# Queries and keys turned one after the other in one PSUM bank, and the freed bank given to the output product and the layer norm

**Profiler page.** The page is one execution under the profiler, slowest core; times in us unless marked ns, Lnnn a source line. Parts: engine busy times, 40 slices in busy tenths (PEclk is TensorE's granted clock), DMA queues, the critical chain, the costliest instruction groups (busy, mean ns, idle before and its releaser), DMA issues. The chain is left out here.

```text
span 2317.0 us, 54663 instructions
## 1 busy us (share of the span) xinstructions
PE 1963.2 (85%) x18114; PEld 1514.6 (65%) x18114; DVE 1580.4 (68%) x2298; ACT 1577.6 (68%) x3136; POOL 1457.7 (63%) x2211
## 2 busy tenths in 40 slices
PE   3999987888888888888888888888888888888885
PEld 2777765666666666666666666666666666666663
DVE  4777756677767767676767767676767767676762
ACT  3666656776767777676767777676767777676762
POOL 3232328776767767676767767676767767676760
PEclk9999999999999999999999999999999999999997
DMA  3000000111111111111111111111111111111111
GB/s 86 8 4 7 4 8 23 34 31 31 29 35 44 28 30 29 31 38 38 29 32 28 28 48 29 31 29 29 38 41 28 28 30 29 49 29 30 29 26 27
DMA packets 153855, 69.87 MB, mean 30 GB/s; under 512 B 39605, under 2 KB 152771, under 8 KB 153795
## 3 DMA queue, kind: packets, MB, share of 16 engines
q1 hardware_dynamic: 153794, 69.17, 11.9%
HBM read 19.77 MB, written 1.05 MB: 9 GB/s over the span
## 5 line engine op out<-in xcount | busy, mean ns | idle before, releaser
L488 POOL TENSOR_TENSOR arena<-arena,rn 128x512 f32<-128x512 f32 x384 | 393.0, 1045 | 25.5
L466 POOL TENSOR_TENSOR arena<-arena 128x512 f32<-128x512 f32 x192 | 245.2, 1277 | 244.7 <-DVE arena L859 244.6
L614 ACT ACTIVATE arena<-PS 128x512 f32<-128x512 f32 x384 | 217.9, 594 | 199.4 <-PE PS L1021 191.2
L457 POOL TENSOR_TENSOR arena<-arena,rinv 128x512 f32<-128x512 f32 x192 | 200.5, 1044 | 241.3 <-DVE rinv L847 241.3
L857 DVE TENSOR_TENSOR arena<-PS,rot 128x1024 f32<-128x1024 f32 x192 | 235.2, 1225 | 107.5 <-ACT arena L614 68.8
L467 POOL TENSOR_TENSOR arena<-arena 128x512 f32<-128x512 f32 x192 | 243.8, 1270 | 0.0
L1055 PE MATMUL PS<-ident,arena 128*128 128x128 f32 x1536 | 213.8, 277 | 28.3 <-POOL arena L488 24.7
L1110 PE MATMUL PS<-pT,arena 128*64 128x160 f32 (+1 forms) x3072 | 231.6, 293 | 4.0 <-DMA pT<-pc 4.0
L859 DVE TENSOR_TENSOR arena<-PS,rot 128x1024 f32<-128x1024 f32 x192 | 233.2, 1215 | 0.0
L861 DVE TENSOR_REDUCE ss<-arena 128x16 f32<-128x1024 f32 x192 | 232.2, 1209 | 0.0
L1110 PEld LDWEIGHTS PS<-pT,arena 128*64 128x64 f32 x3072 | 184.9, 137 | 48.7 <-issue 44.2
(11 more groups left out here) (147 smaller groups left out, 4725.3 us busy)
## 6 DMA issues: line engine op xcount, KB each, us to landing
pT<-pc SPq DMA_DIRECT2D x1152, 32.0 KB, 1.9
w_raw<-in_L_ffn_Wqkv SPq DMA_DIRECT2D x56, 192.0 KB, 2.6
pT<-pc SPq DMA_DIRECT2D x576, 16.0 KB, 1.8
wo<-in_L_ffn_Wo SPq DMA_DIRECT2D x6, 512.0 KB, 3.7
w<-in_L_ffn_W SPq DMA_DIRECT2D x6, 341.0 KB, 3.3
sk<-xT SPq DMA_DIRECT2D x2, 512.0 KB, 6.3
result<-x_tok SPq DMA_DIRECT2D x4, 256.0 KB, 2.8
x_tok<-in_L_attn_x SPq DMA_DIRECT2D x1, 896.0 KB, 5.5
```

The costliest lines, as they stand in the source:

```text
L457: pool.tensor_tensor(p2, p2, rinv[:, k, :].unsqueeze(2).to_broadcast([P, TT * HG, 2 * WIN]), ALU.mult).then_inc(S["pn_set"], 1)
L466: pool.tensor_tensor(s4[:, :, 0:hd], s4[:, :, 0:hd], r4[:, :, hd:DH], ALU.add)
L488: pool.tensor_tensor(dst, src, norm.to_broadcast([P, TT, HG, DH]), ALU.mult).then_inc(S["qn_set"], 1)
L614: act.activation(sq[:, t * 512:(t + 1) * 512], PS[:, t, :], ACT.Square).then_inc(S["sq_set"], 1)
```

**Starting point.**

| | before |
|---|---|
| median of three runs | 2322.07 us |
| profiled execution | 2318.85 us (span 2317.0 us) |
| PE busy | 1963.2 us, 85% of the span |
| DVE busy | 1580.4 us, 68% |
| ACT busy | 1577.6 us, 68% |
| POOL busy | 1457.7 us, 63% |
| granted TensorE clock, mean | 0.989 |
| 800 to 1200 us | PE 342.83, DVE 280.37, ACT 287.69, POOL 280.63 us busy |

**Reference program.**

```python
def attn_layer(x, Wqkv, qs, ksc, Wo):              # 16 heads of 64
    q, k, v = split_heads(x @ Wqkv)
    q, k = l2norm(q) * qs, l2norm(k) * ksc
    q = q * cos * scale + rotate_half(q) * sin * scale
    k = k * cos / scale + rotate_half(k) * sin / scale
    return local_attention(q, k, v) @ Wo           # windows of 32, each sees itself and the one before

def ffn_layer(x, g, bln, W1, b1, W2, b2):
    xn = layer_norm(x) * g + bln
    a, gate = split(xn @ W1 + b1)                  # 341 + 341 columns
    return a * gelu(gate) @ W2 + b2

for i in range(6):
    x = attn_layer(shift_tokens(x), ...) + x
    x = ffn_layer(shift_tokens(x), ...) + x
return x + global_attention(xn) + ...
```

**Modification.** The turned queries and the turned keys now share bank 3: PE turns the queries, ACT copies them out, PE then turns the keys into the same bank, ACT copies them out. Bank 4, so freed, is `FA`: the output product, the centring and the variance of the layer norm. Bank 7 (`FB`) keeps the two products of the feed-forward. The output product is written as two halves, which stand next to each other at the end of the body, and no longer waits for the new state (`f_new`) of the sequence before; the first gate product does. The mask product of the scores is issued ahead of the wait for the copies of queries and keys. In ACT's slots the exponential now stands ahead of the copy of the attention's output. The steps of every engine are written as functions that are called in the order of before, apart from what is named here.

```diff
+VLAG = 3
+AHEAD = 1
+FA, FB = 4, 7
 # PE
-                            wait(pe, free, done(i, g, 2))
-                            for a in range(PR):
-                                for t in range(TT):
-                                    c = (t * 2 + q) * GC + a * P
-                                    last = pe.transpose(PS[:, 3 + q, a * N + t * P:a * N + (t + 1) * P], qn[:, k, c:c + P], ident[:, :])
+            def turn(i, g, q):
+                if not live(i):
+                    return
+                pe.wait_ge(S["qn_set"], 2 * done(i, g) - 1 + q)
+                if q == 0:
+                    wait(pe, "kz_set", done(i, g, 1))
+                else:
+                    pe.wait_ge(S["qT_set"], done(i, g))
+                for a in range(PR):
+                    for t in range(TT):
+                        c = (t * 2 + q) * GC + a * P
+                        last = pe.transpose(PS[:, 3, a * N + t * P:a * N + (t + 1) * P], qn[:, g % 2, c:c + P], ident[:, :])
+                last.then_inc(S[("tq_mm", "tk_mm")[q]], 1)
...
+            def scores(i, g):
...
+                wait(pe, "sub_set", done(i, g, 1))
+                pe.matmul(PS[:, 5, :], ident_bf[:, :], mask_bf[:, :], start=True, stop=False, skip_group_check=True)
+                pe.wait_ge(S["qT_set"], done(i, g))
+                pe.wait_ge(S["kz_set"], done(i, g))
...
-                        pe.wait_ge(S["o_set"], 4 * i)
-                        pe.wait_ge(S["ld_wo"], 16 * ((i - 1 >> 3) + 1))
-                        pe.wait_ge(S["f_new"], START + i - 1)
-                        for c in range(2 * NG):
-                            last = pe.matmul(PS[:, 7, 0:N], wo[:, c, :], oT[:, 1 - parity, c, :], start=(c == 0), stop=(c == 2 * NG - 1))
-                        last.then_inc(S["f_y"], 1)
+            def project_out(f, p, half):
+                if not live(f):
+                    return
+                if half == 0:
+                    pe.wait_ge(S["o_set"], NG * f + 2)
+                    pe.wait_ge(S["ld_wo"], 16 * ((f >> 3) + 1))
+                    wait(pe, "f_xm", f)
+                else:
+                    pe.wait_ge(S["o_set"], NG * f + 4)
+                for c in range(NG * half, NG * half + NG):
+                    last = pe.matmul(PS[:, FA, 0:N], wo[:, c, :], oT[:, p, c, :], start=(c == 0), stop=(c == 2 * NG - 1))
+                if half:
+                    last.then_inc(S["f_y"], 1)
...
+            def gates(f):
+                if not live(f):
+                    return
+                pe.wait_ge(S["f_xn"], f + 1)
+                pe.wait_ge(S["ld_w1"], 16 * ((f >> 3) + 1))
+                pe.wait_ge(S["f_new"], START + f)
+                hidden(f, (0, 1), 1, "f_gm")
...
 # ACT: keys out of bank 3
-                        kt = PS[:, 4, :].rearrange("p (a n) -> p a n", a=PR)
+                kt = PS[:, 3, :].rearrange("p (a n) -> p a n", a=PR)
...
 # the order of one slot (g = 3), PE
+                project(i, 3, p)
+                values(i, 3, p)
+                turn(i, 2, 0)
+                turn(i, 2, 1)
+                turn_probs(i, 1)
+                last_linear(i - 2)
+                scores(i, 2)
+                contract(i - 2)
+                weigh(i, 0, p)
+                project_out(i - 1, 1 - p, 0)
+                project_out(i - 1, 1 - p, 1)
...
 # the order of one slot (g = 3), ACT
+                exponentials(i, 1)
+                take_outputs(i - 1, 3, 1 - p)
+                squares(i, 3)
+                take_values(i, 3, p)
+                take_queries(i, 2)
+                take_keys_T(i, 2)
+                take_probs(i, 1)
+                guess_norms(i, 3)
```

More of the change, by code:

```diff
@@ L220, in sweep @@
         def sweep(eng, body):
-            for i in range(4):
+            for i in range(-1, 4):
                 body(i, i % 2)
-            with eng.Fori(4, ITERS, 2) as i:
+            with eng.Fori(4, ITERS - 2 * AHEAD, 2) as i:
                 body(i, 0)
                 body(i + 1, 1)
-            for i in range(ITERS, ITERS + 2):
+            for i in range(ITERS - 2 * AHEAD, ITERS + 2):
                 body(i, i % 2)
@@ L335, in place @@
                     sp.dma_start(pT[d0:d0 + n, k, slab, :], pc[r:r + n, k, w, :]).then_inc(S[f"moved{k}"], 16)
-            def iteration(i, l, slot):
+            for i in range(ITERS):
+                l, b = i // B, i % B
                 for g in range(NG):
-                    if live(unit(i, g, 2)[0]):
-                        place(i, g)
-                if l is not None:
-                    sp.wait_ge(S["split_lo"], B + i + 1)
[L343 to L357, removed]
+                    place(i, g)
+                    if l and (b, g) == (0, 2):
+                        sp.wait_ge(S["f_y"], B * l)
+                        load_wo(l)
+                    if l and (b, g) == (1, 1):
+                        sp.wait_ge(S["f_am"], 2 * B * l)
+                        load_w1(l)
+                        sp.wait_ge(S["f_y2"], B * l)
+                        load_w2(l)
+                if i + B + 2 < (DEPTH + 1) * B:
+                    sp.wait_ge(S["split_lo"], B + i + 1)
+                    load_piece((i + B + 2) // B % DEPTH, b + 2 & (B - 1), i % 2)
             o_t = out.rearrange("b (t p) d -> p (b t) d", p=P)
@@ L445, in trail_state @@
                                    ALU.subtract).then_inc(S["xl_set"], 1)
[L447 to L496, removed]
@@ new lines, in apply_norms @@
+            def apply_norms(i, g, q):
+                if not live(i):
+                    return
+                k = g % 2
+                pool.wait_ge(S["add_set"], done(i, g))
+                pool.wait_ge(S["rn_set"], done(i, g))
+                wait(pool, ("tq_mm", "tk_mm")[q], done(i, g, 2))
+                dst, src = (a[:, k, :].rearrange("p (t u n) -> p t u n", t=TT, u=2)[:, :, q].rearrange("p t (h d) -> p t h d", d=DH)
+                            for a in (qn, t1))
+                norm = rn[:, k, :].rearrange("p (t u h) -> p t u h", t=TT, u=2)[:, :, q].unsqueeze(3)
+                pool.tensor_tensor(dst, src, norm.to_broadcast([P, TT, HG, DH]), ALU.mult).then_inc(S["qn_set"], 1)
@@ new lines, in body @@
+            def body(i, p):
+                normalise_probs(i - 1, 2)
+                rotate(i, 0)
+                inverse_norms(i, 0)
+                apply_norms(i, 0, 0)
+                apply_norms(i, 0, 1)
+                normalise_probs(i - 1, 3)
+                rotate(i, 1)
+                inverse_norms(i, 1)
+                apply_norms(i, 1, 0)
+                apply_norms(i, 1, 1)
+                split_weight(i, p)
+                normalise_probs(i, 0)
+                rotate(i, 2)
+                inverse_norms(i, 2)
+                apply_norms(i, 2, 0)
+                apply_norms(i, 2, 1)
+                split_state(i + 1, 1 - p)
+                normalise_probs(i, 1)
+                rotate(i, 3)
+                inverse_norms(i, 3)
+                apply_norms(i, 3, 0)
+                apply_norms(i, 3, 1)
@@ L575, in _, with lead_state @@
             g_body(B, 0)
-            def lead_state(i, slot):
-                b = i & (B - 1)
-                act.activation(xh[:, slot, :], sk[:, bass.ds(b, 1), 0:N].squeeze(1), ACT.Copy).then_inc(S["xh_set"], 1)
+            def lead_state(i, p):
+                if not live(i):
+                    return
+                wait(act, "s_qk", TT * done(i, 0, 5))
+                wait(act, "s_v", done(i, 0, 5))
+                act.wait_ge(S["f_new"], START + i + 1 - B)
+                act.activation(xh[:, p, :], sk[:, bass.ds(i & (B - 1), 1), 0:N].squeeze(1), ACT.Copy).then_inc(S["xh_set"], 1)
@@ new lines, in lead_weight, with squares @@
+            def lead_weight(i, p):
+                if not live(i):
+                    return
+                c0 = (((i >> 3) + 1) & 1) * QKV + (i & 7) * PIECE
+                act.wait_ge(S[f"ld_raw{p}"], 16 * ((i >> 1) + B // 2 + 1))
+                act.activation(wh_flat[:, bass.ds(c0, PIECE)], w_raw[:, p * PIECE:(p + 1) * PIECE], ACT.Copy).then_inc(S["split_hi"], 1)
+            def squares(i, g):
+                if not live(i):
+                    return
+                wait(act, "ss_set", done(i, g, 1))
+                for t in range(TT):
+                    act.wait_ge(S["s_qk"], TT * (done(i, g) - 1) + t + 1)
+                    act.activation(sq[:, t * 512:(t + 1) * 512], PS[:, t, :], ACT.Square).then_inc(S["sq_set"], 1)
@@ new lines, in take_values, with guess_norms @@
+            def take_values(i, g, p):
+                if not live(i):
+                    return
+                act.wait_ge(S["s_v"], done(i, g))
+                wait(act, "o_mm", done(i, g, 8))
+                act.activation(v[:, p, g].rearrange("p t n -> p (t n)"), PS[:, 2, :], ACT.Copy).then_inc(S["v_set"], 1)
+            def guess_norms(i, g):
+                if not live(i):
+                    return
+                k, n = g % 2, done(i, g)
```

(257 more changed lines are left out.)

357 lines of the change are left out of this document (122 added, 235 removed).

**Outcome.** The edit cost 3.4% of the run time.

The kernel after the change takes 2402.56 us (median of four runs, 2400.48 to 2403.05), against 2322.05 us before in the same comparison: 1.0343 times the time, 95% interval 1.0325 to 1.0361. It is slower by 80.5 us.

A forecast was written before the change was run, and what follows sets the result against it. PE, busy 343 of 400 us, was taken to set the pace; 1.4 to 2.2 us in each of 48 iterations gave 2322 + 85 - 3, about 2400 us, expected between 2340 and 2450 us.

The forecast's parts named there:

- The chain through the shared bank: Between PE and ACT in each slot: keys' turn waits for the 0.62 us query copy, scores start 0.7 us later.
- Which slots keep the delay: Waits of about 1.0 us for xn and output copy swallow slots 1 and 2; slots 0, 3 keep 0.7 us.
- way to the other side: Delayed keys fit into existing waits, earlier exponential shortens the probabilities' chain, separate bank saves: about 2310 us; faster, chance 0.10.
- The exponential ahead of the output copy: On ACT: pushes the output copy back by about 0.5 us, spending part of the room in PE's waits.
- the room that it spends: PE's waits of about 1.0 us for xn in slot 1 and for the output copy in slot 3.
- The gain of the separate bank: Output product on PE: it lost only 3.6 us in all waiting for the new state; 3 us taken off.

**Why the time came out at 2402.56 us, as forecast, and which steps missed.**

An iteration is one sequence in one layer, and its slots 0 to 3 are its four groups of heads. The forecast was 2400 us, from 1.4 to 2.2 us in each of 48 iterations; measured were 2402.56 us against 2322.05, or 80.5 us more.

**The main cause is the shared bank of the turned queries and keys, together with ACT's exponential put ahead of the output copy.** Put back one by one they show it, each as a ratio to the kernel before: with neither 1.0045, with the new order alone 1.0071, with the shared bank alone 1.0178, with both 1.0343. So the order alone costs 0.26%, the sharing alone 1.33%, and both 2.98%, of which 1.39% (about 32 us) appear only when they meet. The freed bank goes with the sharing in these figures. The 0.26% of the order alone are falls of TensorE's clock, nine of some 0.75 us; without a fall the iteration takes 40.29 us with either order.

**The chain through the shared bank: right.** The prediction said that the keys' turn must wait for the query copy, and that the scores then start 0.7 us later. In slot 3 the stretch from the query turn to the scores grew from 2.87 to 3.51 us, 0.64 us. PE waits 0.91 us for the query copy, and in slot 1, where ACT is late, 1.77 and 1.69 us in turn. The Trainium skill says in "PSUM — Partial Sum Buffer", in "Summary: rules for kernel authors", that while a matmul runs PSUM should be read in a different bank, or at least in a different quadrant. This kernel reads and writes one bank in turn instead, tied by semaphores, and its trace shows the price: PE waits 0.91 us, ACT 0.81, PE 0.29. That it is the chain's length which counts, and not PE's standing still, a run shows that turned the probabilities inside the gap: in slot 3, where they are ready, PE's wait ahead of the keys' turn fell from 0.91 to 0.27 us, that ahead of the scores rose from 0.29 to 0.73 us, and the stretch from the query turn to the scores still took 3.51 us. Where the probabilities were not ready they held the keys up, and the time rose to 2444.93 us.

**Which slots keep the delay: half wrong.** The prediction let the delays of slots 1 and 2 vanish in PE's waits for xn and for the output copy, and let slots 0 and 3 keep 0.7 us each. Against the kernel before, slot 0 grew by 0.68 us and slot 1 by 0.11, as said; but slot 2 grew by 0.39 and slot 3 by only 0.26. The sum of the last two, 0.65, is what was forecast for slot 3 alone. And slot 3's part isn't the bank's: with the bank shared and ACT's old order the slot takes 14.02 us, less than the 14.20 before. Left out of the sum were two more waits with room in them: PE waited 2.1 us an iteration for the normalised probabilities, which the prediction named only in its way to the other side, and 0.5 us for the gated hidden values, and both are gone after the change. By the sharing alone the ordinary iteration grows only from 40.30 to 40.78 us, 0.48 us where at least 1.4 were forecast.

**The exponential ahead of the output copy: seen, and much too small.** The prediction gave it 0.5 us, once, as a part of the room that it spends. With the bank shared it costs 0.76 us an iteration (40.78 to 41.54). In slot 3 PE waits 1.43 us for the output copy instead of 0.91; with the old order put back in that slot alone it fell from 14.46 to 14.02 us and the kernel to 2374.50 us. In slot 1 ACT stands idle 0.29 us until the scores' subtraction is done, and makes the output copy after the exponential and no longer in that gap: the slot is 0.36 us longer than with the old order (10.08 against 9.72). With two banks the same order leaves the ordinary iteration at 40.29 us, where an earlier exponential shortens PE's wait for the probabilities from 2.0 to 1.4 us an iteration. With one bank that wait is already at zero, and nothing is left to shorten.

**The clock: not foreseen.** In every fourth iteration the granted clock drops from 2.4 to 1.2 GHz for about 3.4 us, seven times behind PE's waits of 1.4 and 0.9 us in slot 3, three times behind its waits of 1.8 and 0.7 us in slot 1. These ten iterations are 1.0 to 1.3 us longer than the others, some 12 us in all. The kernel before shows none of it in the same stretch. The sum that holds is 48 times 1.42 us for the ordinary iteration, 68 us, and 12 us for the clock: 80 us. The first projection of the loop also starts 1.9 us later (347.79 against 345.91 us); the spans of the two profiled executions differ by 84.1 us, more than the 80.5 of the medians.

**The gain of the separate bank: small, as said.** It was put at 3 us, from 3.6 us of idle time ahead of the output product that was all taken for its wait for the new state; the row puts only 1.2 us of it down to that state. With output product and layer norm back in bank 7, and the turns still sharing, the kernel takes 2410.30 us against 2402.56, so the bank is worth about 8 us, a tenth of the loss. The 95% intervals of the two ratios just touch (1.0359 to 1.0394, 1.0325 to 1.0361).

**What stays open.** With bank and order both put back, the kernel is 11.0 us over the kernel before; its iterations are 0.18 us longer. The mask product ahead of its wait brings the scores forward by 0.2 us in slot 0, yet ACT's first step on the sum of squares comes 0.09 us later, and by way of xn the first gate product of the feed-forward comes 0.17 us later in the mean. That is nearly the whole 0.18; what moves ACT's step wasn't tried. The loop also starts one iteration earlier, and its first projection comes 1.0 us later. Since both the loss of 80.5 us and this rest are measured against the kernel before, this part belongs to the 80.5 us.

So the total was right by luck, by errors that cancel: the sharing alone was priced too high (at least 1.4 us an iteration, measured 0.48), ACT's order (0.76 us once the bank is shared) and the clock (12 us in all, put at nothing) too low.

**What to carry to other kernels.**

When two results share one buffer, count the whole hand-over (turn, copy, turn, copy) as one chain, and subtract from it every wait that the engine has behind it, each with the row that shows its room; the waits that vanish in the trace after are the ones that were forgotten. A swap in one engine's order that leaves the iteration as it was can cost 0.76 us of it once another change has used up the waits that hid it, so measure such changes one by one and together. Before filling a gap of a busy engine with other work, ask whether the chain beyond the gap gets any shorter.

**What the hardware showed that wasn't expected.**

TensorE's clock fell to 1.2 GHz for about 3.4 us in every fourth iteration of a kernel whose PE is busy 81% of the time. Ahead of the falls PE had waited 1.44 and 0.91 us, with 1.4 us of projections and the query turn between, or 1.77 and 0.72 us in another slot; the kernel before, with waits of up to 1.1 us, shows none between 1000 and 1720 us, nor does the one with bank and order both put back, with waits of up to 1.5 us. With the probabilities turned in between the falls come every 85.3 us, two iterations. They hit whichever work stands there: the keys' turn of 0.63 us took 1.09 us. No run changed the waits alone, so which of them brings the clock down stays open.
